# Token stage: gate and up with stationary weights and 512 moving tokens, router from split rows

**Profile.** One profiled execution on the slowest core, in us unless ns is written; L12 is line 12 of the kernel. 1 busy time (PEld: TensorE's weight loads), 2 busy tenths in 40 slices (PEclk: granted clock), 3 DMA queues, 4 the chain that ended last, 5 costly groups with the idle time before them and its releaser, 6 DMA issues.

```text
span 3757.7 us, 111625 instructions
## 1 busy us (share of the span) xinstructions
PE 3506.2 (93%) x17368; PEld 2882.3 (77%) x17369; DVE 2341.0 (62%) x5897; ACT 1400.8 (37%) x4167; POOL 1712.4 (46%) x1372
## 2 busy tenths in 40 slices
PE   5749999499999999999999999999999999999996
PEld 4638888288787888878888788888888878888885
DVE  6578888555666665666556656666565666656653
ACT  4534444133333333343334333333333334333331
POOL 1111212145555555555555555555555555555543
PEclk9969999699999999999999999999999999999998
DMA  4423333256676666676666766666666677667654
GB/s 144 115 86 121 125 119 117 72 113 142 140 157 152 154 131 158 125 171 141 142 125 146 166 124 130 142 156 128 141 128 125 141 172 160 141 126 168 130 102 75
DMA packets 217557, 502.66 MB, mean 134 GB/s; under 512 B 47504, under 2 KB 47632, under 8 KB 217114
## 3 DMA queue, kind: packets, MB, share of 16 engines
q0 software_dynamic: 129024, 320.94, 44.7%
q1 hardware_dynamic: 87130, 176.22, 14.1%
q10 hardware_dynamic: 1344, 4.85, 0.5%
HBM read 1115.79 MB, written 191.41 MB: 348 GB/s over the span
## 4 chain that ended last, share of the span: by engine, by line
PE 71%; issue 3%; DVE 2%; DMA 2%; DVEq 1%; ACT 1%; ACTq 0%; POOLq 0%; POOL 0%; SPq 0%; another core or an unknown queue 0%
PE e_ps_gu L1658 40%; PE e_ps_y L1677 20%; PE e_ps_x L1627 7%; PE e_ps_h L1687 3%; DMA out<-e_y,e_y_ids 2%; PE e_ps_find L1640 1%; DVE e_w_low L1801 1%; ACT e_w_high L1738 0%; DVEq L1509 0%; DVE e_below L1844 0%; ACT e_xT_high L1746 0%; DVE e_y L1828 0%; ACTq L1509 0%; DVE e_xT_low L1809 0%; DVEq L1801 0%
## 5 line engine op out<-in xcount | busy, mean ns | idle before, releaser
L1589 POOL DMA_INDIRECT out<-e_y,e_y_ids x576 | 974.6, 1692 | 1245.2 <-SPq L1559 646.2
L1581 POOL DMA_INDIRECT e_x<-token_rows,e_x_ids x576 | 612.6, 1063 | 211.7 <-issue 167.1
L1658 PE MATMUL e_ps_gu<-e_w_high,e_xT_high 128*128 x2304 | 680.4, 417 | 19.1 <-issue 9.2
L1658 PE MATMUL e_ps_gu<-e_w_high,e_xT_low 128*128 x2304 | 635.6, 397 | 0.0
L1658 PE MATMUL e_ps_gu<-e_w_low,e_xT_high 128*128 x2304 | 633.0, 397 | 0.0
L1757 ACT ACTIVATE e_silu<-e_ps_gu 128x256 f32<-128x256 f32 x576 | 221.2, 384 | 1008.3 <-PE e_ps_gu L1658 852.7
L1809 DVE TENSOR_TENSOR e_xT_low<-e_ps_x,e_xT_high 128x512 fp32r<-128x512 f32 x576 | 397.4, 690 | 271.5 <-ACT e_xT_high L1746 141.2
L1828 DVE TENSOR_SCALAR e_y<-e_ps_y,e_weight 128x512 f32 (+1 forms) x576 | 430.7, 748 | 212.5 <-PE e_ps_y L1677 179.5
L1658 PEld LDWEIGHTS e_ps_gu<-e_w_high,e_xT_low 128*128 128x128 f32 x2304 | 435.1, 189 | 106.8
L1658 PEld LDWEIGHTS e_ps_gu<-e_w_low,e_xT_high 128*128 128x128 f32 x2304 | 433.1, 188 | 103.1
L1821 DVE TENSOR_TENSOR e_h<-e_silu,e_ps_gu 128x256 f32<-128x256 f32 x576 | 240.4, 417 | 373.8 <-ACT e_silu L1757 301.9
(11 more groups left out here) (300 smaller groups left out, 4245.1 us busy)
## 6 DMA issues: line engine op xcount, KB each, us to landing
e_w_raw<-in_L_ffn_we_gate SPq DMA_DIRECT2D x576, 512.0 KB
e_w_raw<-in_L_ffn_we_up SPq DMA_DIRECT2D x576, 512.0 KB
e_w_raw<-in_L_ffn_we_down SPq DMA_DIRECT2D x576, 512.0 KB
a_x<-in_L_attn_x SPq DMA_DIRECT2D x64, 256.0 KB, 2.7
t_x_in<-in_L_attn_x SPq DMA_DIRECT2D x64, 256.0 KB, 2.7
token_rows<-t_xn SPq DMA_DIRECT2D x64, 256.0 KB, 2.0
out<-t_y_out SPq DMA_DIRECT2D x64, 256.0 KB, 2.0
e_x<-token_rows,e_x_ids POOLq DMA_INDIRECT x576
```

Of the source, the lines that this page charges most:

```text
L1581: pool.indirect_dma_start(x[:, s % XS, :], None, k.rows, bass.IndirectOffsetOnAxis(x_ids[:, s:s + 1], 0)) \
L1589: pool.indirect_dma_start(k.out, bass.IndirectOffsetOnAxis(y_ids[:, s:s + 1], 0), y[:, s % YS, :], None, compute_op=ALU.add).then_inc(adde ...
L1658: last = nc.tensor.matmul(ps_gu[s % 2][:], x[:, s % 2, c, :], w[:, c], start=(n == 0), stop=(n == 3 * DC - 1))
```

**Old kernel.**

- median of three executions: 3763.83 us (3763.72 to 3767.37)
- the profiled execution, its own time: 3759.44 us
- its span: 3757.7 us
- PE / DVE / ACT / POOL busy over the span: 93% / 62% / 37% / 46%
- token stage: groups between 300 and 600 us (44 residual tiles, 4 to a group): 11, so 27.3 us for one
- token stage: DVE op on 128x512 (x + ps_y; low part of xT; y_out): 0.68 to 0.69 us
- token stage: two DVE statistics of 128x512, from start to end: 1.29 us
- token stage: ACT normalization / copy of 128x512: 0.81 / 0.58 to 0.59 us
- token stage: POOL power for the deviation: 1.01 us
- DVE `open_groups`, from its first start to its last end: 371.08 to 373.33 us, 2.25 us
- DVE `group_halves`, likewise: 354.80 to 356.36 us, 1.56 us

**Computes.**

```python
# x: (4, 2048, 512), float32
x = x + ssm(layernorm(x))              # scan over 16 states, then (C * h) @ Wout + b_out
r = layernorm(x)
scores = sigmoid(r @ w_router)         # 64 experts in 8 groups
swb = scores + b_router
# the 4 groups with the largest sum of their two best swb; of them the 8 best experts
topk_w = 2.5 * scores_of_chosen / sum(scores_of_chosen)
y = sum over chosen e of topk_w[e] * ((silu(r @ we_gate[e]) * (r @ we_up[e])) @ we_down[e])
shared = (silu(r @ ws_gate) * (r @ ws_up)) @ ws_down     # 512 -> 256 -> 512, every token
out = x + y + shared
```

**Change tried.** Gate and up take the weights as the stationary operand (128 of the 256 inner features at a time) and the 512 rows of the four tiles as the moving one. Their output has the inner features on the partitions, so `turn_h` and its bank are gone; `sigmoid`, the two products and both parts of hT are made for 128x512 at a time, twice in a group. There are 48 matmuls for gate and up in a group, as before. `w_down` is loaded in an order of its rows that fits, and `down` runs a group behind. The router no longer uses an unsplit copy of xT: both parts of the weights lie side by side as one stationary of 128 columns (`w_r_parts`), over which both parts of xT move in 8 matmuls; ACT copies the result to `rT`, and four matmuls with `fold` add the halves and turn them back. `ps_x` has two banks, `xn` has one half in place of two, and the order of the steps is new on every engine.

```diff
-            act.dma_start(k.w_down[:], k.ws_down.rearrange("(p c) d -> p c d", c=FC)).then_inc(k.shared_loaded, 16)
+            act.dma_start(k.w_down[:], k.ws_down.rearrange("(c p) d -> p c d", p=P)).then_inc(k.shared_loaded, 16)
...
+            nc.gpsimd.tensor_tensor(k.fold[:], k.ident[:, 0:E], k.ident[:, E:P], ALU.add)
+            pool.wait_ge(w_high_ready, 5)
+            nc.gpsimd.tensor_tensor(k.w_r_parts[:, :, E:2 * E], k.w_r[:], k.w_r_parts[:, :, 0:E].bitcast(F32),
+                                    ALU.subtract)
+            pool.drain()
...
+            nc.scalar.copy(k.w_r_parts[:, :, 0:E], k.w_r[:]).then_inc(w_high_ready, 1)
...
-        xT = sb("xT", [P, 2, DC, P])
...
-        h = sb("h", [P, 2, F])
...
+        xn = sb("xn", [P, SUB, D])
+        xT_high = sb("xT_high", [P, 2, DC, SUB * P], F32R)
+        xT_low = sb("xT_low", [P, 2, DC, SUB * P], F32R)
+        sig = sb("sig", [P, SUB * P])
+        hT = sb("hT", [P, SUB * P])
+        hT_high = sb("hT_high", [P, 2, FC, SUB * P], F32R)
+        hT_low = sb("hT_low", [P, 2, FC, SUB * P], F32R)
+        rT = sb("rT", [P, SUB * P])
...
-        ps_x = ps("ps_x", [P, DC, P])
-        ps_r = ps("ps_r", [P, SUB, E])
-        ps_h = ps("ps_h", [P, FC, P])
-        ps_gu = [ps(f"ps_gu{i}", [P, 2, F]) for i in range(2)]
+        ps_x = [ps(f"ps_x{i}", [P, DC, P]) for i in range(2)]
+        ps_rT = ps("ps_rT", [P, SUB * P])
+        ps_r = ps_rT[:, 0:SUB * E].rearrange("p (s e) -> p s e", s=SUB)
+        ps_gate = ps("ps_gate", [P, SUB * P])
+        ps_up = ps("ps_up", [P, SUB * P])
...
+                after(pe, xT_low_ready, i - 1)
+                chunks = xn[:, s, :].rearrange("p (q c) -> p c q", c=DC)
                 for c in range(DC):
...
+                    last = nc.tensor.transpose(ps_x[s % 2][:, c, :], chunks[:, c, :], k.ident[:])
                 last.then_inc(xt_done, 1)
...
+            def gate_up(g, half, n, parts):
+                j, fc = n % 2, n // 2
+                bank = (ps_gate, ps_up)[j]
+                if parts[0] == 0:
+                    pe.wait_ge(xT_high_ready, SUB * (g + 1))
+                    after(pe, (silu_made, hT_made)[j], FC * g + fc)
+                passes = [(x, w, c) for x, w in ((xT_high, k.w_gu_high), (xT_high, k.w_gu_low), (xT_low, k.w_gu_high))
+                          for c in range(DC)]
+                for i in range(6 * parts[0], 6 * parts[-1] + 6):
+                    x, w, c = passes[i]
+                    if i == 2 * DC:
+                        pe.wait_ge(xT_low_ready, SUB * (g + 1))
+                    last = nc.tensor.matmul(bank[:], w[:, j, c, P * fc:P * fc + P], x[:, half, c, :], start=(i == 0),
+                                            stop=(i == 3 * DC - 1))
+                if parts[-1] == 1:
+                    last.then_inc(gu_done, 1)
+            def route(g, half):
+                after(pe, scored, g)
+                pe.wait_ge(xT_high_ready, SUB * (g + 1))
+                for i, x in enumerate((xT_high, xT_low)):
+                    if i == 1:
+                        pe.wait_ge(xT_low_ready, SUB * (g + 1))
                     for c in range(DC):
...
+                        last = nc.tensor.matmul(ps_rT[:], k.w_r_parts[:, c, :], x[:, half, c, :],
+                                                start=(i == 0 and c == 0), stop=(i == 1 and c == DC - 1))
+                last.then_inc(rT_done, 1)
+            def fold(g):
+                pe.wait_ge(rT_kept, g + 1)
+                for s in range(SUB):
+                    last = nc.tensor.matmul(ps_r[:, s, :], rT[:, P * s:P * s + P], k.fold[:], start=True, stop=True)
                 last.then_inc(r_done, 1)
...
+            def down(g, half, s):
+                after(pe, out_made, SUB * g + s)
+                pe.wait_ge(hT_high_ready, FC * (g + 1))
                 for j, (x, w) in enumerate(((hT_high, k.w_down_high), (hT_high, k.w_down_low), (hT_low, k.w_down_high))):
                     if x is hT_low:
...
+                        pe.wait_ge(hT_low_ready, FC * (g + 1))
                     for c in range(FC):
...
+                        last = nc.tensor.matmul(ps_o[:], x[:, half, c, P * s:P * s + P], w[:, c, :],
                                                 start=(j == 0 and c == 0), stop=(j == 2 and c == FC - 1))
                 last.then_inc(o_done, 1)
...
+            def residual_and_down(g, half, s, behind, ahead):
+                if ahead >= 1:
+                    ssm_out(g + 1, 1 - half, s)
+                if behind >= 1:
+                    down(g - 1, 1 - half, s)
             def step(g, half, s, behind, ahead):
...
+                if s == 0:
+                    if behind >= 1:
+                        gate_up(g - 1, 1 - half, 3, (0,))
+                    turn_x(g, half, 2)
+                    if behind >= 1:
+                        gate_up(g - 1, 1 - half, 3, (1,))
+                    turn_x(g, half, 3)
+                elif s == 1:
+                    if ahead >= 1:
+                        ssm_out(g + 1, 1 - half, 0)
+                    route(g, half)
+                    if behind >= 1:
+                        down(g - 1, 1 - half, 0)
+                    gate_up(g, half, 0, (0,))
+                    residual_and_down(g, half, 1, behind, ahead)
+                    gate_up(g, half, 0, (1,))
+                    residual_and_down(g, half, 2, behind, ahead)
+                elif s == 2:
+                    gate_up(g, half, 1, (0,))
+                    residual_and_down(g, half, 3, behind, ahead)
+                    fold(g)
+                    gate_up(g, half, 1, (1,))
                 else:
...
+                    gate_up(g, half, 2, (0, 1))
+                    if ahead >= 1:
+                        turn_x(g + 1, 1 - half, 0)
+                    if behind >= 1:
+                        count(g - 1, 1 - half)
+                    if ahead >= 1:
+                        turn_x(g + 1, 1 - half, 1)
...
             def normalize(g, half, s):
                 if s == 0:
                     act.wait_ge(shift_ready, g + 1)
...
+                    after(act, xn_stored, 16 * SUB * g)
+                after(act, xt_done, SUB * (g - 1) + s + 1)
+                nc.scalar.activation(xn[:, s, :], x1[:, half, s, :], ACT.Identity, bias=shift[:, s:s + 1],
+                                     scale=rstd[:, s:s + 1]).then_inc(normed, 1)
+            def keep_x(g, half, s):
                 act.wait_ge(xt_done, SUB * g + s + 1)
...
+                after(act, gu_done, 2 * FC * (g - 1))
+                nc.scalar.copy(xT_high[:, half, :, P * s:P * s + P], ps_x[s % 2][:]).then_inc(xT_high_ready, 1)
+            def sigmoid(g, fc):
+                act.wait_ge(gu_done, 2 * FC * g + 2 * fc + 1)
+                after(act, silu_made, FC * g + fc)
+                nc.scalar.activation(sig[:], ps_gate[:], ACT.Sigmoid).then_inc(sig_ready, 1)
+            def keep_h(g, half, fc):
+                act.wait_ge(hT_made, FC * g + fc + 1)
+                after(act, o_done, SUB * (g - 1))
+                nc.scalar.copy(hT_high[:, half, fc, :], hT[:]).then_inc(hT_high_ready, 1)
+            def keep_r(g):
+                act.wait_ge(rT_done, g + 1)
+                after(act, r_done, g)
+                nc.scalar.copy(rT[:], ps_rT[:]).then_inc(rT_kept, 1)
+            def score(g, half):
+                act.wait_ge(r_done, g + 1)
+                after(act, weights_ready, g - 1)
+                nc.scalar.activation(scores[:, half], ps_r, ACT.Sigmoid).then_inc(scored, 1)
...
             def step(g, half, s, behind, ahead):
...
+                if s == 0:
+                    if behind >= 1:
+                        sigmoid(g - 1, 1)
+                    keep_x(g, half, 1)
+                    keep_x(g, half, 2)
+                    if behind >= 1:
+                        keep_h(g - 1, 1 - half, 1)
+                    keep_x(g, half, 3)
+                elif s == 1:
+                    if behind >= 2:
+                        keep_counts(g - 2, half)
+                    keep_r(g)
+                    if ahead >= 2:
+                        copy_states(g + 2, half)
+                    sigmoid(g, 0)
+                elif s == 2:
+                    score(g, half)
+                    if ahead >= 1:
+                        normalize(g + 1, 1 - half, 0)
+                        normalize(g + 1, 1 - half, 1)
+                    keep_h(g, half, 0)
                 elif ahead >= 1:
...
+                    normalize(g + 1, 1 - half, 2)
+                    normalize(g + 1, 1 - half, 3)
+                    keep_x(g + 1, 1 - half, 0)
...
+            def keep_low(g, half, s):
+                v.wait_ge(xT_high_ready, SUB * g + s + 1)
+                after(v, gu_done, 2 * FC * (g - 1))
+                at = slice(P * s, P * s + P)
+                nc.vector.tensor_tensor(xT_low[:, half, :, at], ps_x[s % 2][:], xT_high[:, half, :, at].bitcast(F32),
```

(202 more changed lines are left out.)

56 lines of the change are left out of this document (4 added, 52 removed).

**Estimate beforehand.** PE bounds the token stage before (48.26 of 50 us busy); a longer chain through DVE and ACT makes each group 2.2 us longer, 35 us in 16 groups, taken as 30: 3794 us, between 3750 and 3822 in 8 cases of 10.

**Effect.** Change in run time: +1.4%.

The kernel takes 3819.51 us (median of four, 3814.66 to 3821.93) against 3765.6 us for the kernel before in the same session: a ratio of 1.0144, 95% interval 1.0129 to 1.0159. It is slower by about 54 us. The 27.3 us of the table ahead is a count of whole groups in 300 us, so it is a little too long.

What follows compares the result with a forecast made beforehand.

Steps and rivals of the forecast that it cites:

- PE's saving: Token stage, PE: dropping the inner rows' turns (some 0.9 us) and a cheaper router (3.2 to 2.7 us) save 1.4 us a group.
- A chain through DVE and ACT that PE cannot cover: Token stage, last `down` to router: about 15 us against some 11 us of PE matmuls; a group 29.5 us against 27.3.
- The residuals' waits: Token stage, from the router to the last `down`: PE waits about 1 us for residuals besides 13.6 us of work.
- From 35 us down to 30: Whole kernel: 35 us longer in 16 groups, taken as 30 because rougher parts of the sum may return something.
- `choose` as a link of the chain: DVE, token stage: `choose`, 2.55 us, stands after the shifts in the chain from the last `down` to the router.

**Why the prediction held, and where its sum was short.**

**The main cause.** The kernel is slower by 54 us because PE waits longer in every group of the token stage: 6.4 us where it waited 1.5, while its matmuls take 24.5 us where they took 25.9. That is 3.5 us in a group, and 15 times that is 53 us; by the mean of many groups it is 30.7 us against 27.1. About half of it is shown to come from the new order of the work on ACT, DVE and PE: with only the order altered on the three engines, and all products as the change has them, the loss fell from 1.44% to 0.69%, and a group from 30.7 to 28.7 us. The other half is waits as well, 3.9 us a group against 1.5, and its cause is not shown.

**PE's saving: right.** The prediction put it at 1.4 us in a group, for the turns of h that go and the cheaper router; counted in one group of either trace it is 25.9 less 24.5, 1.4 us. Matmuls with the weights stationary step as those before did, 0.93 us for four against 0.94.

**A chain through DVE and ACT that PE cannot cover: right in kind, short in size.** The prediction said that PE would wait each group for work passed through DVE and ACT. From the end of the last `down` to the router about 15 us were forecast, with 11 us of matmuls in it; it is 15.9 (413.67 to 429.60 us), with 11.1 of matmuls. From the router to the end of the last `down` 14.6 us were forecast and 15.0 measured (398.67 to 413.67). The residuals' waits are 1.6 us where 1 was said. That makes a group of 30.9 us where 29.5 were forecast. The mis-sized term is the wait: 4.9 us more than before in place of 3.6. Copying xT's last tile ahead of hT on ACT, which takes the chain's last link away, gave back 0.7 us a group (ratio 1.0114 in place of 1.0144); so the chain did pass there.

**From 35 us down to 30: wrong.** The prediction's sum gave 35 us more for 16 groups, and it rounded this down. The measured loss is 54 us; 3819.5 us is inside the range of 3750 to 3822, but near its upper end.

**`choose` as a link of the chain: wrong.** The prediction put `choose` (2.55 us) and the low part of hT (0.7), 3.2 us together, between the shifts and the low part of xT's first tile. In the trace it is 4.1 us (418.93 to 423.05 us), and what fills it is ACT: its four normalizations, with one copy of hT among them, stand ahead of its copy of that tile, and DVE, done with `choose` and the low part of hT, still waits 0.8 us for it. The prediction left the normalizations out of the chain. That its sum came near is in part luck, since `choose` stood in for them. Placed ahead of the last residual instead of behind the shifts, `choose` made the kernel slower still (ratio 1.0243 to the kernel before): behind the shifts ACT's normalizations cover it, and PE's wait of 0.9 us for it is not where the chain passes.

**Not in the prediction: the clock.** Behind some of PE's waits that stand close together its granted clock is about 0.5 for 3 to 7 us, 1.2 GHz in place of 2.4. The Trainium skill (TensorE: Matmul & The Clock Gate, Part 1) says that a gate passes half or all of the clock's pulses by how busy PE has lately been; the traces agree, with 0.50 and 1.00 as the levels. In the change itself this happens in some groups and costs little: 31.0 and 31.1 us for the two groups up to 400 us, where it is seen, and 30.9 and 30.6 for the next two, without it. But it decides what a reordering brings. PE's order altered alone gave 1.0208 in place of 1.0144, though it removed two waits: the others grew to nearly the same sum (5.9 us against 6.4), stood ahead of the router, and behind them the router and the first `down` took 5.77 us in place of 3.33. The 2.4 us more are the price of the low clock in that group, and the period grew by 1.8 us.

**What stays open.** With all orders altered the kernel is still 0.69% slower than before. The trace shows waits of 0.3 to 1.3 us for each residual, which stands on DVE behind `finish` of the same tile because both use one slot of x1. A third slot was not tried. Whether any order brings PE's 1.4 us home is not shown.

**What to carry to other kernels.**

When a stage has one engine busy for 97% of the time and its order is rewritten in coarser steps, count the new chain through the other engines in full, from the last product to the next that needs it, and compare it with the matmuls that stand beside it; here the work removed from the busy engine, 1.4 us a group, was the smaller term. A wait of the busy engine does not show by itself that the chain passes there: follow what the last link waits for, on every engine, and test it by moving one instruction. Waits of PE that stand together can cost more than their sum, since the granted clock can fall behind them.

**What the runs showed of the hardware.**

- With both copies swapped on ACT, waits of 1.11 and 0.91 us, with one turn of x between them, were followed by 3.5 us at granted clock 0.51. With PE's order altered alone, waits of 0.98, 1.78 and 1.54 us were followed by eight matmuls that took 3.56 us in place of 1.94. With all orders altered, waits of 0.3 to 1.3 us spread over the group left the clock at 1.00 from 300 to 600 us. Such waits do not always bring the clock down: in the change, 1.09 and 1.11 us with one turn between them were followed by a clock of 0.50 from 360 to 363 us, and 1.12 and 0.91 us by a clock of 1.00 from 420 to 428 us. What decides between the two is not shown.
- POOL's product of scores and choice takes longer in the change, 1.05 us (median) where it took 0.68. Before, it ran beside a DVE operation with one input in PSUM (`finish`, 379.12 to 379.80 us, POOL's from 379.37); now it runs beside the low part of hT, both of whose inputs are in SBUF:

```profile
421.56 0.69 DVE L1092 TENSOR_TENSOR t_hT_low<-t_hT,t_hT_high 128x512 fp32r<-128x512 f32 x1
```

```profile
421.73 1.05 POOL L795 TENSOR_TENSOR t_picked<-t_scores,t_chosen 128x256 f32<-128x256 f32 x1 [2.99 <-DVE t_chosen L1167]
```

The Trainium skill (SBUF — State Buffer, Who interferes with whom) says that a DVE instruction with two SBUF inputs contends with a GpSimd instruction that reads SBUF; the 0.37 us more agree with it. It is off the chain here.
